# Gate weight parts made by GpSimd in pieces, the last softmax batch by one instruction, norms by another operation

**Profiler page.** One profiled execution on the slowest core, in us unless ns is written; L12 is line 12 of the kernel. 1 busy time (PEld: TensorE's weight loads), 2 busy tenths in 40 slices (PEclk: granted clock), 3 DMA queues, 4 the chain that ended last, 5 costly groups with the idle time before them and its releaser, 6 DMA issues.

```text
span 163.3 us, 4654 instructions; the slowest of 8 cores (161.5 to 163.3 us)
## 1 busy us (share of the span) xinstructions
PE 150.1 (92%) x1453; PEld 119.2 (73%) x1453; DVE 103.2 (63%) x316; ACT 92.6 (57%) x334; POOL 45.1 (28%) x61
## 2 busy tenths in 40 slices
PE   5969999999999998999999899983899899999992
PEld 2349799999798996888996435951554668999992
DVE  1655897946474459577214683479457887877762
ACT  3045288528567186876662139994657974275420
POOL 1303257325286065226301103708002002100000
PEclk9999999999999999999999999999699999999999
DMA  5899992000000000000005970000000000000000
GB/s 91 181 331 332 321 335 96 4 0 0 4 2 4 2 2 4 0 0 4 4 0 149 227 187 8 4 0 4 0 0 2 2 4 0 0 2 4 0 32 32
DMA packets 3814, 9.69 MB, mean 59 GB/s; under 512 B 720, under 2 KB 1360, under 8 KB 3536
## 3 DMA queue, kind: packets, MB, share of 16 engines
q1 hardware_dynamic: 3792, 9.41, 19.9%
HBM read 9.15 MB, written 0.26 MB: 58 GB/s over the span
## 4 chain that ended last, share of the span: by engine, by line
PE 72%; ACT 10%; issue 6%; DVE 5%; DMA 5%; SPq 1%; POOL 0%; DVEq 0%; ACTq 0%; POOLq 0%
PE bank L400 8%; PE bank L1345 8%; PE bank L334 7%; PE bank L345 7%; ACT at_exp L1123 6%; PE bank L1414 5%; PE bank L428 5%; DMA wqk<-in_wqk 5%; PE bank L443 5%; PE bank L414 4%; PE bank L806 2%; DVE norm_z L175 2%; PE bank L1201 2%; PE bank L1462 2%; PE bank L1215 1%
## 5 line engine op out<-in xcount | busy, mean ns | idle before, releaser
L486 ACT ACTIVATE pc_exp<-bank,pc_neg_max 128x128 f32<-128x128 f32 x64 | 22.7, 375 | 7.1 <-DVE pc_neg_max L601 7.1
L645 POOL TENSOR_TENSOR pc_probs<-pc_exp,pc_exp_rsum 128x512 f32<-128x512 f32 x16 | 16.7, 1042 | 26.7 <-DVE pc_exp_rsum L608 20.7
L1123 ACT ACTIVATE at_exp<-bank,at_neg_max 128x64 f32<-128x64 f32 x64 | 16.9, 340 | 3.3 <-DVE at_neg_max L1135 3.3
L400 PE MATMUL bank<-pc_kvT,pc_q 128*128 128x128 f32 x128 | 16.5, 276 | 0.4 <-issue 0.4
L400 PEld LDWEIGHTS bank<-pc_kvT,pc_q 128*128 128x128 f32 x128 | 15.5, 191 | 1.1 <-issue 0.8
L497 ACT ACTIVATE pc_probsT<-bank 128x512 f32<-128x512 f32 x16 | 9.6, 606 | 10.6 <-PE bank L414 10.6
L486 ACT ACTIVATION_READ_ACCUMULATOR pc_exp<-bank,pc_neg_max 128x1 f32 x64 | 13.7, 214 | 0.0
L521 DVE COPY pc_v<-bank 128x512 f32<-128x512 f32 x16 | 10.9, 682 | 4.2 <-PE bank L345 3.9
L1355 ACT ACTIVATE mg_silu<-bank 128x256 f32<-128x256 f32 x18 | 6.7, 384 | 11.5 <-PE bank L1345 8.7
L601 DVE TENSOR_REDUCE pc_neg_max<-bank 128x4 f32<-128x512 f32 x16 | 11.0, 685 | 3.5 <-PE bank L400 3.4
L806 PE MATMUL bank<-zero 128*128 128x512 bf16 x46 | 12.6, 388 | 0.0
(11 more groups left out here) (185 smaller groups left out, 384.0 us busy)
## 6 DMA issues: line engine op xcount, KB each, us to landing
w<-in_w SPq DMA_DIRECT2D x2, 1024.0 KB, 11.8
wqk<-in_wqk SPq DMA_DIRECT2D x4, 384.0 KB, 8.2
wg<-in_wg SPq DMA_DIRECT2D x1, 576.0 KB, 6.5
wu<-in_wu SPq DMA_DIRECT2D x1, 576.0 KB, 10.2
wd<-in_wd SPq DMA_DIRECT2D x1, 576.0 KB, 9.7
kv<-in_kv SPq DMA_DIRECT2D x2, 256.0 KB, 6.5
wv<-in_wv SPq DMA_DIRECT2D x1, 512.0 KB, 10.4
wout<-in_wout SPq DMA_DIRECT2D x1, 512.0 KB, 10.7
```

The source lines that it names most:

```text
L400: mm = pe.matmul(bank[c % 2][:, k * P:(k + 1) * P], self.q[:, b, h:h + 2, :], self.kvT[:, b, :], start=True, stop=True)
L486: e = act.activation(self.ex[i][:, k, :], bank[i][:, k * P:(k + 1) * P], ACT.Exp, bias=self.nmax[i][:, k:k + 1], scale=-1.0, accum_out=sel ...
L645: pool.tensor_tensor(self.pn[n % 2][:], self.ex[n % 2][:], self.rz[n % 2][:].unsqueeze(2).to_broadcast((P, 4, P)), ALU.mult).then_inc(self ...
L1123: e = act.activation(self.ex[i][:, j, :], bank[i][:, j * S:(j + 1) * S], ACT.Exp, bias=self.nmax[i][:, j:j + 1], scale=-1.0, accum_out=Non ...
```

**Timings so far.**

| | before |
|---|---|
| median of 3 runs | 165.59 us (165.19 to 166.82) |
| profiled execution, its time | 164.79 us |
| its span, slowest core | 163.3 us (cores 161.5 to 163.3) |
| TensorE busy | 150.1 us (92%) |
| VectorE busy | 103.2 us (63%) |
| ScalarE busy | 92.6 us (57%) |
| GpSimd busy | 45.1 us (28%) |
| chain that ended last | PE 72%, ACT 10%, issue 6%, DVE 5%, DMA 5% |

**Task.**

```
x = x + L0_xattn(ctx, layernorm(x))            # 16 heads of 64, keys from ctx and x
x = x + L0_ffn(layernorm(x))                   # 8 experts, each takes its top 16 tokens
x = x + L1_xattn(layernorm(x), ctx, ctx, fside, mask)
    # 16 heads of 8; attn = softmax(q k / sqrt(8) + neg) * group_prob; out = attn v wo + b
x = x + L1_ffn(layernorm(x))
    # shared expert (128 wide) plus 16 experts (64 wide), weighted by the top 2 of a softmax:
    # y = (silu(x Wg) * (x Wu)) Wd
```

**Modification.**

- GpSimd makes both parts of the gate and up weights, in six pieces of 384 columns (a copy for the high part, a subtraction for the low one), and the selection matrix in two pieces of 512 columns. ScalarE does none of them. The gate matmuls of blocks 0, 3 and 6 each wait for their two pieces.
- For the fourth batch of scores of each half VectorE subtracts minimum and scores into the exp buffer (128x512), and ScalarE takes all exps by one instruction in place, instead of eight with a bias of one column. The other three batches stay.
- The norms are applied by scalar_tensor_tensor with the reciprocal deviation broadcast, instead of tensor_scalar.
- All four lists are changed: the weight pieces and the clearing of two buffers (mx0:0, mx1:0) stand elsewhere on GpSimd, one table entry of ScalarE (tb:5) moves from the end to the first layer, some entries swap, and the idle matmuls change in place and number.

```diff
-            dve.tensor_scalar(self.z[:, k, :], self.x(k), self.mv[:, k, 0:1], self.rstd[:, k:k + 1], ALU.subtract,
-                              ALU.mult).then_inc(self.s_z.sem, 1)
+            dve.scalar_tensor_tensor(self.z[:, k, :], self.x(k), self.mv[:, k, 0:1],
+                                     self.rstd[:, k:k + 1].to_broadcast((P, D)), ALU.subtract, ALU.mult
+                                     ).then_inc(self.s_z.sem, 1)
...
 # MaskedScores.scalar
+            if b == HB - 1:
+                if half == 0:
+                    act.wait_ge(*self.s_sub.at(1))
+                    act.activation(self.ex[i][:], self.ex[i][:], ACT.Exp, scale=-1.0).then_inc(self.s_e.sem, 1)
+                return
...
 # MaskedScores.vector
+        b = self.batch(k, 2)
+        if b == HB - 1:
+            dve.wait_ge(*self.s_mn.at(b + 1))
+            dve.wait_ge(*self.s_t.at(b - 1))
+            dve.wait_ge(*self.s_sum.at(b // 2))
+            dve.tensor_tensor(self.ex[b % 2][:], self.banks[b % 2][:].rearrange("p (j s) -> p j s", j=2 * NJ),
+                              self.nmax[b % 2][:].unsqueeze(2).to_broadcast((P, 2 * NJ, S)), ALU.subtract
+                              ).then_inc(self.s_sub.sem, 1)
...
 # MixtureWeights
+    PIECE = 3
+    STEPS = 2 * BLOCKS // PIECE
...
+    def split(self, k):
+
+        return ("wg", "wu")[k % 2], slice(k // 2 * self.PIECE * P, (k // 2 + 1) * self.PIECE * P)
...
+    def gpsimd(self, pool, k):
+        if k < self.STEPS:
+            name, cols = self.split(k)
+            self.G.wait(pool, name)
+            pool.tensor_copy(self.high[name][:, cols], self.G[name][:, cols]).then_inc(self.s_hi, 1)
+            pool.wait_ge(self.s_hi, k + 1)
+            pool.tensor_tensor(self.low[name][:, cols], self.G[name][:, cols], self.high[name][:, cols].bitcast(F32),
+                               ALU.subtract).then_inc(self.s_lo, 1)
         else:
-            act.wait_ge(self.G.loaded["sel"][0], 16 * P // (2 * E1))
-            act.activation(self.sel[:], self.G["sel"][:], ACT.Copy).then_inc(self.s_sel, 1)
...
+            cols = slice((k - self.STEPS) * 4 * P, (k - self.STEPS + 1) * 4 * P)
+            pool.wait_ge(self.G.loaded["sel"][0], 16 * P // (2 * E1))
+            pool.tensor_copy(self.sel[:, cols], self.G["sel"][:, cols]).then_inc(self.s_sel, 1)
...
 # GateUp.tensor
+            if m % mw.PIECE == 0:
+                pe.wait_ge(mw.s_lo, 2 * (m // mw.PIECE + 1))
             if m == 0:
-                pe.wait_ge(mw.s_lo, 2)
...
 # ORDER, cut to the second half of the scalar list and the gpsimd list
-        "as0:7 mw:0 as0:11 tb:4 ec1:15:16 as0:12 ec1:19 as0:16:17 ao0:3 mw:1 ao0:7 as0:21 as1:1 as0:22 as1:3 "
-        "ao0:11 mw:2 ao0:15 as1:6:7 as1:11:12 as1:16 mx0:1 as1:17 mx0:5 as1:21:22 ao1:3 mg0:1 ao1:7 mg0:4 mg0:7 "
...
+        "tb:4 ec1:15:16 as0:12 ec1:19 as0:16:17 ao0:3 as1:1 ao0:7 as0:21 as1:3 ao0:11 ao0:15 as1:6:7 as1:11:12 "
+        "mx0:1 ao1:3 as1:16 mx0:5 ao1:7 as1:17 as1:21 mg0:1 mx0:10 ao1:11 mg0:4 mg0:7 ao1:15 mg0:10 mg0:13 mg0:16 "
...
-        "mx1:0 st:0:1 mx0:0 st:5 st:2 st:6 kv:0 pc:7 pc:14 pc:21 pc:28 pc:35 pc:42 pc:49 kv:2:4 pc:56 kv:5 kv:1 "
-        "kv:6 pc:63 pc:70 kv:7 pc:77 ec0:0 pc:84 kv:8 pc:91 pc:98 pc:105 kv:9 pc:112 ec0:12 ec1:0 ec0:21 ec1:12 "
-        "mw:0 as0:0 as0:8 as0:13 ec1:21 as0:18 mw:1 as0:23 ao0:16 as1:8 as1:13 as1:18 as1:23 as1:0 ao1:16 "
+        "st:0:1 st:5 st:2 pc:7 st:6 pc:14 pc:21 pc:28 pc:35 pc:42 pc:49 kv:0 pc:56 kv:2:4 pc:63 pc:70 pc:77 ec0:0 "
+        "pc:84 pc:91 kv:1 pc:98 pc:105 pc:112 ec0:12 kv:5 ec1:0 kv:6:7 ec0:21 kv:8 mx1:0 kv:9 as0:8 mw:0 ec1:12 "
+        "mw:1:2 as0:13 ec1:21 as0:18 as0:23 mw:6 mw:3 as0:0 ao0:16 mx0:0 as1:8 as1:13 as1:0 as1:18 as1:23 mw:4 "
+        "mw:7 mw:5 ao1:16 "
```

More of the change, by code:

```diff
@@ L1063, in __init__ @@
         self.s_s, self.s_mn = sem("s_s", HB), sem("s_mn", HB)
+        self.s_sub = sem("s_sub")
         self.s_e = sem("s_e", HB)
@@ L1117, in scalar @@
             if half == 0:
-                act.wait_ge(*self.s_mn.at(b + 1))
-                if b >= 2:
+                if b < HB - 1:
+                    act.wait_ge(*self.s_mn.at(b + 1))
+                if 2 <= b < HB - 1:
                     act.wait_ge(*self.s_t.at(b - 1))
                     act.wait_ge(*self.s_rz.at(b - 1))
+            if b == HB - 1:
[3 more added lines that the diff above has]
+                return
             for j in range(half * NJ, half * NJ + NJ):
@@ L1288, in vector @@
         pass
+    def split(self, k):
+        return ("wg", "wu")[k % 2], slice(k // 2 * self.PIECE * P, (k // 2 + 1) * self.PIECE * P)
     def scalar(self, act, k):
[L1291 to L1294, removed]
-        else:
-            act.wait_ge(self.G.loaded["sel"][0], 16 * P // (2 * E1))
-            act.activation(self.sel[:], self.G["sel"][:], ACT.Copy).then_inc(self.s_sel, 1)
[L1299 to L1304, removed]
+        pass
+    def gpsimd(self, pool, k):
[6 more added lines that the diff above has]
+                               ALU.subtract).then_inc(self.s_lo, 1)
+        else:
+            cols = slice((k - self.STEPS) * 4 * P, (k - self.STEPS + 1) * 4 * P)
+            pool.wait_ge(self.G.loaded["sel"][0], 16 * P // (2 * E1))
+            pool.tensor_copy(self.sel[:, cols], self.G["sel"][:, cols]).then_inc(self.s_sel, 1)
 class GateUp:
@@ L1457, in spread @@
             pe.wait_ge(*self.s_ctc.at(1))
+        if m == 5:
+            pe.wait_ge(self.mw.s_sel, 2)
         if m == 2 and self.before:
```

**Effect.** The edit saved 0.59% of the run time.

| | before | after |
|---|---|---|
| median | 165.25 us (15 runs) | 164.40 us (163.64 to 166.59, 15 runs) |
| ratio, after to before | | 0.9941, 95% interval 0.9921 to 0.9961 |
| profiled execution, its time | 164.79 us | 166.59 us |
| its span, median of the cores of each die | 162.0 and 162.2 us | 161.5 and 161.5 us |

The change makes the kernel 0.6% faster, 0.9 us, where 4.1 us were forecast. The first fence is the page after, the second the clock row of the page before, the third the cores after with span and mean granted clock.

A forecast was written before the change was run, and what follows sets the result against it. The prediction took the chain from 97 to 133 us to run through ScalarE's exps and VectorE's norm, not TensorE. Savings of 2.1, 0.7, 0.6 and 0.7 us sum to 4.1, giving 161.5 us, range 158.9 to 164.3.

The forecast's parts named there:

- the norm: Norm of half 1 at 111.32 us waits for GpSimd's 1152-column subtraction; new operation or short pieces take 2.1 us off.
- the weight copies: ScalarE loses its weight copies, one at 100.28 us on the chain, and the selection matrix copy; counted at 0.7 us.
- the merged exps: Last batch of each half: one exp of 0.6 us replaces 1.9 us, VectorE adds 0.68; counted at 0.6 us.
- the earlier mixture: ScalarE reaches the transposed input of the mixture ahead of a batch's second exps; counted at 0.7 us.
- From 134 us TensorE has no gaps, and an earlier start carries through: From about 134 us the chain is gapless TensorE, nothing to gain there; an earlier start carries to the end.
- The strongest way to slower: GpSimd's pieces ahead of norm power and reciprocal copies hold attention outputs and VectorE: 167.5 us; slower by over 1%: 0.07.

**Why the prediction was wrong.**

**In short.** All of the gain comes from one thing, and the rest of the change costs most of it again. With GpSimd's 1152-column subtraction moved out of the way of one norm, and nothing else changed, the kernel before takes 161.4 us instead of 165.2; the whole change takes 164.4. The prediction added up four savings: the norm, the weight copies, the merged exps, the earlier mixture. The first was real and too small, the other three, 2.0 us together, brought nothing or a loss, and what the new lists cost stood in the sum at nothing. From the first minimum of scores to the last addition (core 0) the changed kernel takes 140.8 us, and the one with only the subtraction moved 138.4. Of these 2.4 us, 0.9 go to key products of GpSimd beside two other norms, 0.5 to the merged exps, about 0.7 to the order of the lists with their idle matmuls, and 0.3 were not separated; of the 3.0 us between the two times, 0.6 lie outside these stretches and stay open. That the forecast, 161.5 us, is near the 161.4 of the other kernel is chance.

**What bounds, and the largest term: right in the neighbour, half wrong in the cure.** The prediction said that the norm of half 1, which ended with GpSimd's 1152-column subtraction, waited for it, and that 2.1 us would go, through the new operation or through short pieces. It read the norm's second instruction as ending at 114.04 us; there it starts, on the slowest core, as the chain of waits and VectorE's timeline before show:

```profile
114.04 0.35 DVE norm_z L175
```

```profile
111.32 3.05 DVE L175 TENSOR_SCALAR norm_z<-resid,norm_meanvar,norm_rstd 128x128 f32<-128x128 f32 x2
```

It was the first instruction that was held until GpSimd's end, so the reading of the neighbour stands. The wait did go (3.05 to 0.61 us), and it is the cause of all the gain. With that subtraction moved by one place in GpSimd's list, and nothing else changed, the kernel before took 161.4 us instead of 165.2, a ratio of 0.9753 (0.9722 to 0.9783). The new norm operation alone took 165.4 us and its pair still 2.97 us beside a GpSimd subtraction of 2.72 us. So "through the new operation" was wrong; what helps is that no long instruction of GpSimd runs beside it. With the pieces alone on top of the moved subtraction, none of them beside it, the pair takes 0.60 us.

The Trainium skill, SBUF — State Buffer, section "SBUF: two separate sides", says that VectorE and GpSimd share one port pair as an exclusive lock, and that an operation of VectorE with two SBUF inputs contends for it as well as one in a two-port mode. That both kinds of operation wait, this case's traces show: 2.97 us for scalar_tensor_tensor, 3.05 for tensor_scalar, 0.6 for either alone.

**The term was also too small.** While that norm waited, TensorE was busy for 4.9 of 8 us, and its granted clock was then 0.71 on the mean for 5 us, between its levels of 1.2 and 2.4 GHz. The stretch from the second layer's result of half 1 to the third layer's of half 0 took 12.8 us on two cores, 13.9 to 14.6 on the other six, and 10.4 with the subtraction moved. The two cores of 12.8 us kept a granted clock of 1.00 there. The time is that of the slowest core, so the wait was worth 2.4 us, and what went with the clock up to 1.8 more.

**What the sum lacked: the new lists make waits of the same kind elsewhere.** This took back 0.9 us. The prediction looked for collisions with the weight pieces only. The changed list moves GpSimd's key products (128x512, 0.7 us each) beside the norms at 88 and 92 us, whose pairs go from 0.60 to 1.42 and 0.98 us, on the chain. With the products moved ahead, into GpSimd's idle time, the changed kernel took 163.5 us instead of 164.4 (ratio 0.9880, 0.9855 to 0.9904), and the two stretches up to the second layer's results got 0.86 us shorter.

**ScalarE's weight copies, counted at 0.7 us: 0.** Between the second layer's results of the halves, where the first of them lay on the chain, the kernel before took 19.7 us with the copies, and the changed kernel with its key products moved ahead took 19.7 without. With the pieces alone on top of the moved subtraction it took 162.7 us, not less than 161.4. The 1.2 us of the first copy became waiting: in the changed kernel ScalarE waits 0.99 us for a minimum at that place.

**The merged exps, counted as a gain of 0.6 us: a loss.** The instruction took the 0.6 us foreseen (0.63 to 0.65), VectorE's subtraction its 0.68. But alone, on top of the moved subtraction, they made 161.4 into 163.2 us: ScalarE waits for VectorE's subtraction (0.71 us) ahead of its copy for the next half, TensorE waits for that copy 0.75 us instead of 0.25, and the last stretch grew by 0.46 us. The changed kernel has the copy ahead of the exp, so there the 0.46 us are the loss that is shown. Netting the two durations treated engines that wait for each other as one queue.

**ScalarE reaching the mixture's input earlier, counted at 0.7 us: 0.** It now starts 4.46 us after the third layer's result of half 0, and 4.34 before. ScalarE stood idle for 2.5 us ahead of it. Before, four exps of half 1's third batch ran there, from 3.17 us into this stretch on; now that batch starts at 5.35.

**"From 134 us TensorE has no gaps, and an earlier start carries through": wrong.** The stretch from the third layer's result of half 0 to the end grew from 37.8 to 39.0 us. TensorE's useful work there is the same 278 matmuls, so what is not done early comes at the end. The third gate block starts 12.6 us into the stretch after the change and 10.9 before. VectorE's list puts the minimum of half 1's third batch behind other entries (3.7 us into the stretch instead of 2.3), and the table load and the first silu come later too, the silu 10.5 us into the stretch instead of 9.9. The silu alone doesn't decide it: with the merged exps alone it came at 9.0 us, and the stretch still took 38.3. With the old order and its idle matmuls restored and the key products moved, the stretch took 38.7 us, of which 0.4 were a new collision of one subtraction of VectorE (0.82 instead of 0.41 us) with GpSimd's bias addition. What the order costs, about 0.7 us, is a difference of two runs; it was not run by itself, nor apart from the idle matmuls.

**The strongest way to slower** named GpSimd's pieces holding the power and the reciprocals. The pieces take 0.51 and 1.00 us each, and they do hold other work of GpSimd. With the pieces alone on top of the moved subtraction, the product for half 1's choice of experts stood behind a reciprocal copy and the first of them, TensorE waited 0.43 us for it, and the second layer's result of half 1 came 0.4 us later. In the changed lists this cost does not show (19.7 us, with the key products moved). That the pieces cost the last stretch anything was not seen.

**What to carry to other kernels.**

When an instruction of VectorE is many times longer than its siblings, look at GpSimd's timeline beside it before looking at its operation: moving the neighbour is one list entry, and here that beat the whole change by 1.9%. After any change of a GpSimd list, compare the longest and the median duration of every VectorE group again, all groups, since the collision moves rather than goes. And when work is moved between engines in fixed order, read the cost at the point where they wait for each other, not from the sum of busy times.

**What the runs showed of the hardware that was not expected.**

- A scalar_tensor_tensor of 128x128 with a broadcast operand waits for GpSimd just as a tensor_scalar does: 2.97 and 3.05 us for a pair, 0.6 alone. Whether it is held by a subtraction of 1152 columns or by key products of 512, it ends shortly after GpSimd's instruction (89.16 us after 89.02). By its record the held tensor_scalar starts 0.10 us ahead of the subtraction (111.32 and 111.42 us) and yet waits to its end, so the starts in a profile don't tell which of the two will wait.
- A tensor_tensor of two SBUF inputs (128x256) goes from 0.41 to 0.82 us beside a GpSimd addition of 0.72 us, while a reduction that reads PSUM (`at_neg_max`) keeps its 0.68 to 0.69 us beside a GpSimd subtraction of 1.00 us (core 0 after, at 116.89 beside 116.86).
- A wait of TensorE of 2.43 us for VectorE was followed by a drop of its clock on six of eight cores, 0.56 to 0.82 of full on the mean from 115 to 120 us, and by none on the other two. With GpSimd's subtraction moved and the wait gone, every core had a mean of 0.997 or more over the whole kernel. With the old order of the fourth layer in the changed kernel a wait of 2.23 us was followed by 0.79 and 0.57 on two cores and by 1.00 on a third, and the last stretch took 40.5, 42.0 and 39.5 us on them.
